# Loading the first group's query rows behind their own store, and splitting projection units in pairs, in a fused attention kernel on eight cores

**Trace summary.** One profiled execution on the slowest core, in us unless ns is written; L12 is line 12 of the kernel. 1 busy time (PEld: TensorE's weight loads), 2 busy tenths in 40 slices (PEclk: granted clock), 3 DMA queues, 4 the chain that ended last, 5 costly groups with the idle time before them and its releaser, 6 DMA issues. The chain is left out here.

```text
span 368.8 us, 4423 instructions; the slowest of 8 cores (355.3 to 368.9 us)
## 1 busy us (share of the span) xinstructions
PE 262.7 (71%) x1453; PEld 149.1 (40%) x1453; DVE 249.8 (68%) x585; ACT 177.9 (48%) x373; POOL 158.2 (43%) x123
## 2 busy tenths in 40 slices
PE   6898578797997888788878999944773530165282
PEld 1787541233333243233335588832330200155181
DVE  0852519989857878574636949995456999999500
ACT  1123553065675376369752634231739494692020
POOL 6551017008999999950012000000206596776030
PEclk9999965589999899899998999985885555559768
DMA  5798589300007206221000000000000000000000
GB/s 166 236 249 240 167 187 293 70 0 3 1 2 178 8 2 197 75 74 47 2 0 0 2 0 0 3 0 20 8 0 1 0 1 0 0 2 0 0 0 21
DMA packets 13853, 20.78 MB, mean 56 GB/s; under 512 B 6025, under 2 KB 10809, under 8 KB 13314
## 3 DMA queue, kind: packets, MB, share of 16 engines
q1 hardware_dynamic: 12850, 19.13, 20.0%
q10 hardware_dynamic: 976, 1.33, 1.2%
HBM read 18.01 MB, written 2.50 MB: 56 GB/s over the span
## 5 line engine op out<-in xcount | busy, mean ns | idle before, releaser
L1357 DVE CUSTOM_DVE_ANT_0 psum<-psum,bias_q 128x640 f32<-128x640 f32 x80 | 64.8, 840 | 18.4 <-PE psum L240 18.0
L1466 ACT ACTIVATE arena<-psum 128x512 f32<-128x512 f32 x70 | 39.9, 601 | 26.0 <-DVE psum L1379 23.7
L240 PE MATMUL psum<-arena 114*128 114x512 bf16 (+1 forms) x160 | 41.1, 350 | 9.1 <-DVE small L1357 2.4
L1379 DVE TENSOR_TENSOR psum<-psum,bias_q 128x256 f32<-128x256 f32 (+3 forms) x73 | 34.9, 496 | 13.8 <-PE psum L1300 13.0
L1582 POOL TENSOR_TENSOR bias_k<-bias_q,arena 128x512 f32<-128x512 f32 x26 | 32.8, 1277 | 20.6 <-ACT bias_q L1768 16.4
L1889 DVE TENSOR_TENSOR_SCAN late<-psum,bias_k 128x512 f32<-128x512 f32 x32 | 37.3, 1205 | 5.5 <-ACT psum L1762 3.8
L1648 PE MATMUL psum<-arena,picks 96*128 96x128 bf16 (+1 forms) x59 | 15.7, 383 | 35.4 <-ACT bias_q L1768 18.6
L1762 ACT ACTIVATE psum<-arena,a_rep 128x512 f32<-128x512 f32 (+1 forms) x64 | 32.1, 529 | 16.8 <-DVE late L1889 13.2
L1915 POOL CAST arena<-arena 32x640 bf16<-32x640 f32 x1 | 1.2, 1239 | 69.6 <-DVE arena L1813 69.6
L1300 PE MATMUL psum<-arena 114*128 114x512 bf16 (+3 forms) x80 | 28.0, 372 | 2.9 <-ACT bias_k L1466 1.9
L1321 PE MATMUL psum<-arena 128*32 128x512 f32 (+1 forms) x200 | 27.2, 504 | 0.6 <-ACT bias_k L1466 0.5
(11 more groups left out here) (203 smaller groups left out, 599.7 us busy)
## 6 DMA issues: line engine op xcount, KB each, us to landing
bias_q<-strip_dram SPq DMA_DIRECT2D x4, 768.0 KB, 9.5
arena<-qk_dram SPq DMA_DIRECT2D x16, 160.0 KB
arena<-in_x SPq DMA_DIRECT2D x4, 512.0 KB, 9.6
arena<-qk_dram SPq DMA_DIRECT2D x16, 80.0 KB
wfc<-in_wfc SPq DMA_DIRECT2D x1, 1024.0 KB, 17.0
wpj<-in_wpj SPq DMA_DIRECT2D x1, 1024.0 KB, 9.7
late<-in_wfc SPq DMA_DIRECT2D x1, 1024.0 KB, 6.9
late<-in_wpj SPq DMA_DIRECT2D x1, 1024.0 KB, 10.4
```

Source lines behind the costliest of these rows:

```text
L240: last = pe.matmul(out[:, a:min(a + 512, n)], lhsT, rhs[:, a:min(a + 512, n)], start=start, stop=stop)
L1357: dve.tensor_tensor_reduce(out=slot(e)[:, 0:L], in0=slot(e)[:, 0:L], in1=bias_q[:, w0:w0 + L], scale=1.0, scalar=LOWEST, op0=ALU.add, op1= ...
L1379: dve.tensor_tensor(ps, ps, left, ALU.add).then_inc(biased, 1)
L1466: act.activation(probs[k % 2 * per_kt + hh], slot(e)[:, 0:BANK], ACT.Exp).then_inc(exp_done, 1)
```

**Starting point.**

| | us |
|---|---|
| median of 3 runs | 378.22 (372.96 to 378.69) |
| the profiled execution, its own time | 373.32 |
| its span, slowest core (core 7) | 368.8 |
| spans of the odd cores | 368.5, 368.8, 366.6, 368.9 |
| spans of the even cores | 359.1, 359.0, 355.3, 358.3 |
| PE / VectorE / ScalarE / GpSimd busy | 262.7 / 249.8 / 177.9 / 158.2 |

**Task.**

```
h = einsum('bhid,oi,od->bho', x, weighted_sum, weight)      # 4 x 512 x 256
h = concatenate([h, txt], axis=1)                           # 4 x 640 x 256
h = h + attention(layernorm(h))      # 16 heads of 16, relative-position bias:
    qkv = x @ w_qkv.T;  scores = q k^T * D**-0.5 + bias
    out = softmax(scores) @ v;  out = out @ w_proj.T + b_proj
h = h + spiking_mlp(layernorm(h))    # relu^2 MLP, five threshold steps
h = h + state_space(layernorm(h))    # selective scan over 16 states, own layer norm
h = h + ternary_mlp(layernorm(h))    # ternary weights plus a rank-16 term, relu^2
```

**Modification.**

- PE: the turning of the fourth tile is placed behind the first halves of the first two query/key units instead of ahead of them.
- ScalarE and VectorE: units are split in pairs (0 and 1, then 2 and 3): both high parts, then both middle parts on ScalarE; both rests, then both low parts on VectorE.
- Values: four banks (two in the first pair, two in the second) instead of two; the first value tile is copied behind the splits of the second pair of units, as before.
- Loads: the query side of the first group is loaded as soon as the query store has landed, then the key side behind the key store. The far rows of groups 1 and 2 are loaded behind the first group's stack and behind the second group's stack, instead of ahead of the stores.

```
--- before.py
+++ after.py
@@ -538,12 +538,13 @@
                 if step:
                     last.then_inc(qk_full, 1)
 
-            turn_next(NT - 2)
             pe.wait_ge(wqkv_ready, 1)
             pe.wait_ge(turned_out, FIRST_TILES)
             pe.wait_ge(reversed_out, FIRST_TILES)
-            for u in range(3):
+            for u in range(2):
                 query_key(u, 0)
+            turn_next(NT - 2)
+            query_key(2, 0)
             turn_next(NT - 1)
             query_key(3, 0)
             pe.wait_ge(turned_out, NT)
@@ -1063,7 +1064,10 @@
             return near_queries(kt)[1] > BANK if j == HG else g * HG + j not in PE_ADDED
 
         def v_bank(i):
-            return pair[0][:, i % 2 * 512:i % 2 * 512 + E]
+            b = i % V_BANKS
+            return pair[b // 2][:, b % 2 * 512:b % 2 * 512 + E]
+
+        V_BANKS = 4
 
         def near_queries(kt):
 
@@ -1106,23 +1110,28 @@
                     load_far(g)
 
                 for side in range(2):
-                    for blk, prt, n in STACK_RUNS[side]:
-                        first = ((side * KC + g * HG * DH // P) * 3 + prt) * P + g * HG % (P // DH)
-                        src = bass.AP(qk_dram.tensor, first * L, [[P // DH * L, n * DH], [1, HG * L]])
-                        sp.dma_start(stack[blk * DH:(blk + n) * DH, s, side, :, :]
-                                     .rearrange("p h t -> p (h t)"), src)\
-                          .then_inc(stack_in[s], 16)
+                    load_side(g, side)
+
+            def load_side(g, side):
+                s = g % SLOTS
+                for blk, prt, n in STACK_RUNS[side]:
+                    first = ((side * KC + g * HG * DH // P) * 3 + prt) * P + g * HG % (P // DH)
+                    src = bass.AP(qk_dram.tensor, first * L, [[P // DH * L, n * DH], [1, HG * L]])
+                    sp.dma_start(stack[blk * DH:(blk + n) * DH, s, side, :, :]
+                                 .rearrange("p h t -> p (h t)"), src)\
+                      .then_inc(stack_in[s], 16)
 
             sp.wait_ge(prep["far_out"], 16 * 4)
             sp.wait_ge(mix["mixed"], NT - 1)
-            for g in range(SLOTS):
-                load_far(g)
+            load_far(0)
             store(0)
             store(1)
-            for done in parts_out[0:2]:
-                sp.wait_ge(done, 16)
-            load(0)
+            for side in range(2):
+                sp.wait_ge(parts_out[side], 16)
+                load_side(0, side)
+            load_far(1)
             load(1)
+            load_far(2)
             store(2)
             store(3)
             sp.dma_start(prep["wpj2"][:, :, :], t["wpj2"]).then_inc(pj_in, 16)
@@ -1229,10 +1238,10 @@
             mix["pe"](pe)
             pe.wait_ge(ones_set, 1)
             for i in range(NT):
-                if i == 0:
-                    pe.wait_ge(parts_done, 1)
-                if i >= 2:
-                    pe.wait_ge(v_out, i - 1)
+                if i % 2 == 0 and i < V_BANKS:
+                    pe.wait_ge(parts_done, i // 2 + 1)
+                if i >= V_BANKS:
+                    pe.wait_ge(v_out, i - V_BANKS + 1)
                 for k in range(KC):
                     last = pe.matmul(v_bank(i), prep["y_rev"][:, k, i * P:(i + 1) * P], wqkv[:, k, 2 * E:3 * E],
                                      start=k == 0, stop=k == KC - 1)
@@ -1333,13 +1342,17 @@
         def _(dve):
             mix["dve"](dve)
             step = Chain(dve, chain)
-            for u in range(4):
-                dve.wait_ge(high_done, u + 1)
-                dve.tensor_tensor(rest[:, u % 2, :], pair[u][:, 0:L], part[u][:, 0, :],
-                                  ALU.subtract).then_inc(mid_in, 1)
-                dve.wait_ge(mid_done, u + 1)
-                dve.tensor_tensor(part[u][:, 2, :], rest[:, u % 2, :], part[u][:, 1, :],
-                                  ALU.subtract).then_inc(parts_done, 1)
+            for two in (0, 2):
+                for u in (two, two + 1):
+                    dve.wait_ge(high_done, u + 1)
+                    if two:
+                        dve.wait_ge(parts_done, u - 1)
+                    dve.tensor_tensor(rest[:, u % 2, :], pair[u][:, 0:L], part[u][:, 0, :],
+                                      ALU.subtract).then_inc(mid_in, 1)
+                for u in (two, two + 1):
+                    dve.wait_ge(mid_done, u + 1)
+                    dve.tensor_tensor(part[u][:, 2, :], rest[:, u % 2, :], part[u][:, 1, :],
+                                      ALU.subtract).then_inc(parts_done, 1)
             for e in events:
                 kind, g, i = e
                 if kind == "max" and i == 0:
@@ -1392,15 +1405,22 @@
         def _(act):
 
             mix["act"](act)
-            for u in range(4):
-                act.wait_ge(qk_full, u + 1)
-                act.activation(part[u][:, 0, :], pair[u][:, 0:L], ACT.Copy).then_inc(high_done, 1)
-                act.wait_ge(mid_in, u + 1)
-                act.activation(part[u][:, 1, :], rest[:, u % 2, :], ACT.Copy).then_inc(mid_done, 1)
-            for i in range(NT):
+            def take_value(i):
                 act.wait_ge(v_full, i + 1)
                 act.activation(vaug[:, i, :, 0:DH], v_bank(i).rearrange("p (h r) -> p h r", h=H), ACT.Copy)\
                    .then_inc(v_out, 1)
+
+            for two in (0, 2):
+                for u in (two, two + 1):
+                    act.wait_ge(qk_full, u + 1)
+                    act.activation(part[u][:, 0, :], pair[u][:, 0:L], ACT.Copy).then_inc(high_done, 1)
+                for u in (two, two + 1):
+                    act.wait_ge(mid_in, u + 1)
+                    act.activation(part[u][:, 1, :], rest[:, u % 2, :], ACT.Copy).then_inc(mid_done, 1)
+                if two:
+                    take_value(0)
+            for i in range(1, NT):
+                take_value(i)
 
             def take_extra(e):
                 kind, _, i = e
```

**Effect.** Run time went down by 0.62%.

With the change the kernel took 372.9 us (median of 20 runs, 369.14 to 378.13), against 375.59 us before (20 runs, 371.93 to 381.4). The ratio is 0.9938 with a 95% interval of 0.9912 to 0.9964, so the change is worth 2.3 us (0.0062 x 375.6), and between 1.4 and 3.3 us. Measured again on one chip beside the kernel before, it gave 0.9912 (0.9879 to 0.9946). Ratios, and differences of medians between two changed kernels, leave out the few executions in which the cores of one die ran longer at a lower granted clock; the numbers of runs count all.

The account below looks back on a forecast made before the run. The prediction took the chain of split, store and load ahead of the first score block as the bound; an earlier block gains 1.8 to 2.7 us, in sum about 2.3 us (0.6%), likeliest 375 us, between 370 and 378.5.

Parts of the forecast that it names:

- The chain of split, store and load bounds the stage: Ahead of the first score block: the kernel waits for split, store and load; the block at 53.23 us is released by a load.
- Splitting in pairs: Splits of units 0 and 1: unit 0's low part ends at about 41.0 us instead of 40.6, unit 1's 42.0 instead of 42.95.
- the 3 us of the query store: Query store to DRAM: lands about 3 us behind its issue, at 44.0 to 44.3 us, when four query loads go out.
- The gain at the block: First score block: starts at 50.5 to 51.5 us instead of 53.23, a gain of 1.8 to 2.7 us.
- Four value banks and earlier splits: Value projections: end near 46 us instead of 51.4; worth nothing alone, but without it PE would hold the gain back.
- Moving the turn gives nothing: Fourth tile's turn on PE: moving it gains nothing, as PE has the same work in a row there.
- Behind the first block VectorE paces the stage: Behind the first block: VectorE paces the maxima at 0.78 us and PE waits for it, so the gain passes through.
- The way to the other side: Strongest counter-case, about 380 us: shared DMA queues and lower granted clock; slower by over 2% was given 0.04.
- The loads part: Within the 380 us case: query loads, second store and far rows share DMA queues, so the last load lands no sooner.
- The clock part: Within the 380 us case: PE's longer idle stretch ahead of the blocks costs granted clock in the stage behind.

Follow-up runs that it names:

- engines' new order alone: The whole change (pairs, four banks, the turn moved) with the order of loads of the kernel before; ratio to the kernel before 0.998 (0.9942 to 1.0019), 13 runs.

**Why the prediction was right.**

The main cause of the 0.62% is the earlier end of one chain: the queries and keys of the first group are split into three parts, stored to DRAM and loaded back, and the first score block waits for the load. From the first split instruction to the first score block the odd cores, which end last, took 16.96 us before and 13.83 us after. Two terms are given back: moving the turn of the fourth tile costs 0.10 us, and behind the longer wait the first maxima take about 0.2 us more. From the last tile's normalisation to the transposing of the first group's maxima that leaves 39.4 us before and 36.6 us after, 2.8 us, where the time fell by 2.3 us (1.4 to 3.3). (Here and below, an interval on the odd cores is the mean of the four.)

That the time follows this interval is shown best by delay: with 44 matmul instructions that nobody reads ahead of the first block the interval was 4.5 us longer than with the whole change on the same chip, and the median time 4.5 us longer (5.2 us by the two ratios); with the first loads put behind all four stores it was 4.7 us longer and the time 3.7 us. The interval from normalisation to transposing is the sum of three readings of each odd core's trace; its change is set beside the measured one, both in per cent of 375 us:

| kernel | interval, us | change of it | time measured, 95% |
|---|---|---|---|
| before | 39.4 | | |
| whole change | 36.6 | -0.75% | -0.62% (-0.88 to -0.36) |
| whole change, other chip | 36.4 | -0.80% | -0.88% (-1.21 to -0.54) |
| two value banks | 36.6 | -0.73% | -1.28% (-2.15 to -0.41) |
| new order of loads alone | 37.8 | -0.43% | -0.75% (-1.09 to -0.42) |
| engines' new order alone | 38.5 | -0.22% | -0.20% (-0.58 to +0.19) |
| 44 matmul instructions ahead of the blocks | 40.9 | +0.40% | +0.51% (+0.17 to +0.84) |
| loads behind all four stores | 41.3 | +0.51% | +0.36% (-0.02 to +0.73) |

Every measured range holds the value that its trace gives, but the ranges are wide beside a gain of 0.7%. The kernel with the new loads alone is at the edge, and why it gained as much as the whole change is not settled; so the runs don't show in time, only in the traces, how much each part of the change gives. The 39.4 us of before come from one profiled execution, in which the odd cores' heads (first split to first block) differ by 2.7 us.

Rows of the DMA view (what is stored, bytes, us from issue to landing) bear on the second point below. They are of core 7: the query store before, the key store before, the query store after.

```profile
qk_dram<-arena SPq DMA_DIRECT2D x1, 480.0 KB, 4.0
...
qk_dram<-arena SPq DMA_DIRECT2D x1, 480.0 KB, 2.8
...
qk_dram<-arena SPq DMA_DIRECT2D x1, 480.0 KB, 2.8
```

Point by point:

- *The chain of split, store and load bounds the stage.* Right. In the kernel before, the block was released by a load on all eight cores. With the engines' new order alone, and the loads as before, PE waited at least 6.7 us for that load on the odd cores and the ratio was 0.998.
- *Splitting in pairs ends unit 0 at 3.6 us behind the first split and unit 1 at 4.6 us; the query store lands 3 us behind its issue; the last key load goes out at 10.0 us; the block follows in 3 to 4 us.* The first three were right: 3.6 and 4.5 us, and 2.83 us to land on the odd cores. The last two missed by a little, one each way: the last of the eight loads was issued at 9.6 us, and the block followed 3.8 to 4.4 us behind it, 4.2 us in the mean. But the 3 us of the query store had no ground in the kernel before, where only the key store landed so fast. The query store took 3.97 us on core 7 and 4.4 to 5.5 us on the other seven. It came down to 2.83 us because the far rows of two groups no longer run just ahead of it, which the forecast did not count; that this term came out is in part luck. The Trainium skill, "DMA: Bandwidth & Descriptors", section "Anatomy of one DMA", gives about 2.0 us plus the bytes at 436 GB/s for a transfer issued from GpSimd; by it an estimate for the 480 KB store is 3.1 us. The traces, with SyncE issuing, show 2.83 us for it when the far rows ahead of it had been issued long before, and 4.84 us right behind them.
- *The gain at the block is 1.8 to 2.7 us.* Too small for the cores that count. It was taken from core 7 alone, which had the shortest head of the kernel before (15.84 us) and gained 2.4 us. The odd cores gained 3.1 us in the mean. The missing part is the term that the prediction left out: the far rows of groups 1 and 2, which no longer run just ahead of the query store. In the kernel before they held the issue of the first store back as well on two cores, by 1.9 us on core 1 and 0.6 us on core 0. With them put back ahead of the stores the odd cores' heads were 14.96 us in the mean, 1.1 us more, and 2.2 us more on core 1. With the query loads made to wait for both stores they were 15.08 us, 1.3 us more. Both are readings of one profiled execution.
- *Four value banks and earlier splits end the value projections near 46 us (8.6 us behind the first split), and without that PE would hold the gain back.* Right for the two together: the values end at 8.3 us, and with the new loads alone, where they end at 15.2 us on most cores, the head is 15.74 us. But the four banks are not what it takes: with the pairs and two banks the values end at 9.9 us, 4.0 us ahead of the block on core 1, and the head is 13.86 us. The two further banks gave nothing.
- *Moving the turn gives nothing.* Nearly: from the last normalised tile to the first split it took 5.87 us on all eight cores before and 5.97 us after, a loss of 0.10 us; with the turn left in its place it stayed at 5.87 us.
- *Behind the first block VectorE paces the stage, so the gain passes through.* Right. Delaying the block by 4.8 us on the odd cores behind a row of matmuls whose results nobody reads raised the median time by 4.5 us beside the whole change on the same chip.
- *The way to the other side, about 380 us: loads in each other's way and a lower clock.* The loads part did not come: the last load went out 1.9 us earlier behind the first split than before on core 7. The clock part came true and was small. TensorE idled 5.5 us and worked at 0.50 of full clock, 1.2 GHz, in the 16.5 us behind; up to the transposing of the maxima it took 16.77 us. With TensorE busy up to the block the clock was 0.62 to 0.71 in the mean on the odd cores, partly 1.2 and partly 2.4 GHz, and it took 16.51 us. The Trainium skill, "TensorE: Matmul & The Clock Gate", section "What's actually happening", calls the throttled state the default and says that activity releases it, which these two stretches agree with. The price stayed small because the stretch is not PE's.

The forecast of 375 us stood 2 us above the median of 372.9 us. With the gain of 2.3 us it stands for a kernel before of 377.3 us, between the values then at hand (373.0 to 378.7 us), where 20 runs have their median at 375.6 us. That the gain came out at just the 2.3 us forecast is luck: the forecast had left out about 0.8 us on one side and 0.3 us on the other, the trace gives 2.8 us, and the measurement allows 1.4 to 3.3 us.

**What to carry to other kernels.**

Where a stage waits for data that goes out to DRAM and comes back, measure from the last input to the first consumer on every core and not on one: a transfer that nobody waits for, issued just ahead of a store that somebody does wait for, made the first consumer 0.6 to 2.2 us later on three of the four odd cores and only 0.2 us later on the fourth. Start each half of a reload behind its own half of the store (waiting for both put the first block 1.3 us later), and keep unrelated loads behind both. Buffers that end a producer earlier than the load it is waited for with are worth nothing; here one constant, changed back, showed that.

**What the runs showed of the hardware.**

The odd cores run the same program on the same amount of work, and their spans differ by 6.2 us in the profiled execution of the kernel after. Part of the difference comes in steps. From the end of the attention to the first scan, nothing of which the change touches, an odd core took about 81.4, 83 to 83.6 or 85.2 us, in every kernel here; the scans themselves took 50.1 us each time from the first start to the last. Windows over that stretch in the kernel after, core 1 and core 7:

```profile
188.00:273.20 85.20, 67.88 (x259) 47.71 (x260) 58.38 (x163) 32.46 (x87) 6.08 (x7) 0.86 0.02 4
```

```profile
186.00:267.30 81.30, 63.41 (x259) 45.38 (x260) 58.36 (x163) 32.46 (x87) 6.08 (x7) 0.92 0.01 4
```

Instructions and the other engines' busy time are the same; the granted clock is 0.86 against 0.92 (means over time at 1.2 and at 2.4 GHz), PE is busy 4.5 us longer, and the stretch is 3.9 us longer. In the kernel after, the two longest cores (370.7 and 369.6 us) are the two with 85.2 us here. It is not the only difference: from the last of these scans to the end an odd core took 44.5 to 49.7 us, and the slowest core is not always the one with the longest stretch. With differences of several us of this kind in each execution, a gain of 2.8 us at the head of the kernel could not be seen in the spans of two single executions. What decides on which core a step falls was not tried.
